# The last attention stage's weights loaded and squared during the graph layer, flags by transposes, VectorE and ScalarE work exchanged

**Profiler page.** How to read it: one execution, slowest core, us unless ns; L and a number is a source line. 1 busy time by engine, 2 the same in 40 slices (tenths; PEclk the granted TensorE clock), 3 DMA queues, 4 the chain that set the end, 5 groups by cost and what they waited for, 6 DMA issues and landing times. The chain is left out here.

```text
span 2293.1 us, 61373 instructions
## 1 busy us (share of the span) xinstructions
PE 2056.0 (90%) x26446; PEld 1358.4 (59%) x26446; DVE 2023.3 (88%) x2717; ACT 1409.4 (61%) x2188; POOL 931.0 (41%) x534
## 2 busy tenths in 40 slices
PE   6888878578687799999999999999999999998786
PEld 5655445345476466666666666666666666665564
DVE  7578876499657699999999999999999999999995
ACT  4422235499621467766767666776667676676774
POOL 2259960146400244444444444444444444432221
PEclk9999976588888799999999999999999999999998
DMA  3000000535101321021110211201210200123432
GB/s 127 1 1 0 0 0 1 101 58 76 30 1 18 85 53 37 22 57 39 43 43 31 52 35 39 53 25 39 53 44 30 57 30 30 34 57 65 71 66 47
DMA packets 176818, 94.73 MB, mean 41 GB/s; under 512 B 158552, under 2 KB 163864, under 8 KB 176432
## 3 DMA queue, kind: packets, MB, share of 16 engines
q1 hardware_dynamic: 176560, 90.94, 18.1%
HBM read 80.09 MB, written 10.83 MB: 40 GB/s over the span
## 5 line engine op out<-in xcount | busy, mean ns | idle before, releaser
L535 ACT ACTIVATE x_sb<-x_sb,hid_neg_max 128x1024 f32<-128x1024 f32 x576 | 661.6, 1153 | 286.6 <-DVE hid_neg_max L450 286.4
L459 DVE STREAM_TRANSPOSE hid_weights_t<-x_sb 128x1024 f32<-128x1024 f32 x576 | 710.0, 1233 | 2.7 <-ACT x_sb L535 2.3
L450 DVE CUSTOM_DVE_ANT_0 x_sb<-ps_score,adj_mask,row_scale 128x1024 f32<-128x1024 f32 x512 | 636.7, 1244 | 16.9 <-PE ps_score L318 15.9
L338 PE MATMUL ps_low<-hid_weights_t,hid_x_rep 32*64 32x256 f32 x18432 | 576.2, 383 | 11.7 <-ACT hid_share L565 11.3
L318 PE MATMUL ps_score<-hid_y_hi,hid_xs 128*128 128x512 f32 x1152 | 522.9, 454 | 32.4 <-DVE hid_neg_max L450 27.1
L338 PEld LDWEIGHTS ps_low<-hid_weights_t,hid_x_rep 32*64 32x64 f32 x18432 | 391.9, 132 | 171.0 <-issue 100.1
L318 PE MATMUL ps_score<-hid_y_lo,hid_xs 128*128 128x512 f32 x1152 | 458.1, 398 | 0.0
L645 POOL TENSOR_TENSOR hid_z<-hid_z,hid_inv_cols 128x1024 f32<-128x1024 f32 x64 | 194.0, 3031 | 552.5 <-ACT hid_z L543 552.5
L318 PEld LDWEIGHTS ps_score<-hid_y_hi,hid_xs 128*128 128x128 f32 x1152 | 217.7, 189 | 257.9 <-issue 155.2
L318 PEld LDWEIGHTS ps_score<-hid_y_lo,hid_xs 128*128 128x128 f32 x1152 | 219.2, 190 | 44.0 <-issue 15.0
L637 POOL TENSOR_TENSOR hid_y_wide<-hid_y_wide,hid_y_hi 128x1024 f32<-128x1024 f32 x64 | 153.8, 2403 | 194.3 <-ACT hid_y_wide L526 194.3
(11 more groups left out here) (363 smaller groups left out, 3059.6 us busy)
## 6 DMA issues: line engine op xcount, KB each, us to landing
hid_inv_cols<-hid_inv_rows SPq DMA_DIRECT2D x64, 512.0 KB, 3.7
hid_x_rep<-hid_row_space SPq DMA_DIRECT2D x64, 256.0 KB, 5.7
gat_x_rep<-gat_row_space SPq DMA_DIRECT2D x32, 256.0 KB, 5.7
gat_e_wide<-gat_e_space SPq DMA_DIRECT2D x8, 512.0 KB, 6.5
marks<-hid_mark_rows SPq DMA_DIRECT2D x8, 512.0 KB, 5.2
x_sb<-in_x SPq DMA_DIRECT2D x4, 512.0 KB, 5.8
hyp_neighbours<-in_adj SPq DMA_DIRECT2D x4, 512.0 KB, 6.6
edge_adj_high<-in_adj SPq DMA_DIRECT2D x4, 512.0 KB, 9.1
```

What stands on the lines that cost most here:

```text
L338: ins = pe.matmul(m.ps_low[c * F:(c + 1) * F, a, 0:NT * Q], x_rep[a * Q:(a + 1) * Q, batch_of(g) % 2, b, :], weights_t[a * Q:(a + 1) * Q, ...
L450: dve.tensor_tensor_reduce(ring[:, i % RING, :], m.ps_score[:, i % 2, :], mask, scale, HUGE, ALU.add, ALU.min, neg_max[:, g % 2, t:t + 1]) ...
L459: dve.transpose(weights_t[:, g % 2, :, t, :], ring[:, i % RING, :].rearrange("p (b j) -> p b j", j=Q)).then_inc(tile_turned, 1)
L535: act.activation(ring[:, i % RING, :], ring[:, i % RING, :], ACT.Exp, scale=-1.0, bias=neg_max[:, g % 2, t:t + 1], accum_out=row_sum[:, g ...
```

**Timings so far.**

- device time, median of 3 (range): 2296.45 us (2292.72 to 2299.33)
- profiled execution: time, span: 2295.11 us, 2293.1 us
- busy over the span: TensorE 90%, VectorE 88%, ScalarE 61%, GpSimd 41%
- granted TensorE clock, mean: 0.936
- graph layer, 626 to 739 us: TensorE 92.45 us, VectorE 75.74 us, ScalarE 27.13 us busy; granted clock 0.86
- start of last attention, 739 to 766 us: TensorE 14.53 us, VectorE 3.97 us, ScalarE 7.43 us, GpSimd 5.00 us busy; granted clock 0.56; DMA share 0.89
- last attention, from 766 us on: two thirds of the span

**Reference program.**

```python
# third layer ("graph layer"): two rounds of adj @ z @ w with relu
for i in range(L):
    h = jnp.einsum('mn,bnf->bmf', A, z)
    z = jnp.einsum('bmf,fg->bmg', h, weights[i])
    z = jax.nn.relu(z)
x = x + z
h = jnp.maximum(_layernorm(x, axis=-1), 0.0)
# fourth layer ("last attention"): 8 heads, then one output attention
def gat_layer(x, graph, W, b):
    h = x @ W
    s = jnp.einsum('bnd,bmd->bnm', h, h) * graph
    s = jnp.where(s == 0.0, NEG_INF, s)
    a = jax.nn.softmax(s, axis=2)
    return jnp.einsum('bnm,bmd->bnd', a, h) + b
```

**Patch.** Five parts. (1) The weights of the last attention are loaded, and the gram blocks made in one bank pair and split by one wide copy and one wide subtraction, at the graph layer's beginning; wh_t no longer shares the buffer weights_t. (2) In the tile loop VectorE only takes the reciprocal, and ScalarE scales each of tiles 0 to 6 with eight Relu activations; VectorE still finishes tile 7. (3) Flags and counts are turned by transposes in place of fp32 matmuls. (4) The first head's product is split by VectorE from the bank, with no copy by ScalarE. (5) The last attention's start issues no weight loads.

```diff
...
-            for place, src in w.loads:
-                sp.dma_start(place, src).then_inc(weights_loaded, 16)
             sp.dma_start(x_saved, m.x[:].rearrange("p t b f -> p (t b f)")).then_inc(x_copied, 16)
...
-            pe.wait_ge(weights_loaded, 16 * len(w.loads))
             pe.wait_ge(x_split, 2)
-            for h in range(HEADS):
-                if h > 1:
-                    pe.wait_ge(gram_split, h - 1)
-                w2 = wh_t[:, h, :, :].rearrange("p a f -> p (a f)")
-                pe.matmul(m.ps_low[:, h % 2, 0:P], w2, w2, start=True, stop=True).then_inc(gram_ready, 1)
-            pe.wait_ge(gram_split, HEADS)
             project(0)
...
             split_rows(0, 0)
             split_rows(0, 1)
-            for h in range(HEADS):
-                dve.wait_ge(gram_hi, h + 1)
-                dve.tensor_tensor(gram[1][:, h, :], m.ps_low[:, h % 2, 0:P], gram[0][:, h, :],
-                                  ALU.subtract).then_inc(gram_split, 1)
+            dve.wait_ge(y_hi, 1)
+            dve.tensor_tensor(y_wide[:], wide(y_banks(0)), y[0][0][:], ALU.subtract).then_inc(y_copied, 1)
+            dve.wait_ge(y_copied, 1)
+            dve.wait_ge(marks_loaded, 16)
+            dve.tensor_tensor(y[0][1][:], y_wide[:], m.marks[:], ALU.add).then_inc(y_split, 1)
             dve.wait_ge(x_copied, 16)
...
-            for h in range(HEADS):
-                act.wait_ge(gram_ready, h + 1)
-                act.copy(gram[0][:, h, :], m.ps_low[:, h % 2, 0:P]).then_inc(gram_hi, 1)
             round_y(0)
-            copy_y(0)
             round_y(1)
...
-            split_y(0)
             for g in range(UNITS + 2):
...
         @block.sync
         def _(sp):
+            for place, src in last.squares:
+                sp.dma_start(place, src).then_inc(squares_loaded, 16)
             sp.wait_ge(cleared, len(g.clear))
             for place, src in g.loads:
                 sp.dma_start(place, src).then_inc(weights_loaded, 16)
+            for place, src in last.loads:
+                sp.dma_start(place, src).then_inc(last_loaded, 16)
...
+            def square_weights():
+                pe.wait_ge(squares_loaded, 16 * len(last.squares))
+                for h in range(HEADS):
+                    w2 = last.wh_t[:, h, :, :].rearrange("p a f -> p (a f)")
+                    ins = pe.matmul(gram_bank[:, h * P:(h + 1) * P], w2, w2, start=True, stop=True)
+                ins.then_inc(gram_ready, 1)
...
+            square_weights()
             turn(0)
             project_first(0)
             for q in range(QB):
+                if q == 1:
+                    pe.wait_ge(gram_split, 1)
...
             for t in range(NT):
-                ins = pe.matmul(m.ps_score[0:B, 1, t * P:(t + 1) * P], zero[:, t, :], m.ident[:],
-                                start=True, stop=True)
+                ins = pe.transpose(m.ps_score[0:B, 1, t * P:(t + 1) * P], zero[:, t, :], m.ident[:])
...
             for t in range(NT):
-                ins = pe.matmul(m.ps_low[:, 0, t * B:(t + 1) * B], counts[:, t * P:(t + 1) * P],
-                                m.ident[0:B, 0:B], start=True, stop=True)
+                ins = pe.transpose(m.ps_low[:, 0, t * B:(t + 1) * B], counts[:, t * P:(t + 1) * P],
+                                   m.ident[0:B, 0:B])
...
+            def finish_tile(t):
+                act.wait_ge(inv_t_ready, t + 1)
+                for b in range(B):
+                    act.activation(m.h[:, t, b, :], m.h[:, t, b, :], ACT.Relu, scale=var_t[:, t, b:b + 1])
+
             square(0)
             root(0)
             square(1)
             copy_turned(0)
             round_first(0)
+            act.wait_ge(gram_ready, 1)
+            act.copy(last.gram[0][:].rearrange("p h c -> p (h c)"), gram_bank).then_inc(gram_hi, 1)
             root(1)
...
                 if t:
                     root_tile(t - 1)
+                    finish_tile(t - 1)
...
+            def invert_tile(t):
+                dve.wait_ge(std_t_ready, t + 1)
+                dve.reciprocal(var_t[:, t, :], var_t[:, t, :]).then_inc(inv_t_ready, 1)
...
             centre(2)
+            dve.wait_ge(gram_hi, 1)
+            gram_lo = last.gram[1][:].rearrange("p h c -> p (h c)")
+            dve.tensor_tensor(gram_lo, gram_bank, last.gram[0][:].rearrange("p h c -> p (h c)"),
+                              ALU.subtract).then_inc(gram_split, 1)
             bend(0, 0)
...
                 find_lives(t)
                 if t:
-                    finish_tile(t - 1)
+                    invert_tile(t - 1)
...
```

More of the change, by code:

```diff
@@ L71, in sem @@
             return nc.alloc_semaphore(f"{name}_{n}")
-        wh_t, wz, wo, bias, weights_t = w.wh_t, w.wz, w.wo, w.bias, w.weights_t
-        gram = split(nc, ctx, name + "_gram", [P, HEADS, P])
+        wz, wo, bias, gram = w.wz, w.wo, w.bias, w.gram
+        weights_t = sb("weights_t", [P, 2, NB, NT, Q])
         ring = m.x[:].rearrange("p (r t) b f -> p r (t b f)", r=RING)
@@ L103, in last_attention @@
         col_rows = nc.dram_tensor("hid_col_rows", (B, P, NT), BF16).ap()
-        gram_ready = sem("gram_ready")
-        gram_hi = sem("gram_hi")
-        gram_split = sem("gram_split")
         x_copied = sem("x_copied")
@@ L110, in last_attention @@
         out_rows_loaded = sem("out_rows_loaded")
-        weights_loaded = sem("weights_loaded")
         rows_saved = sem("rows_saved")
@@ L637, in split_y @@
                 pool.tensor_tensor(y_wide[:], y_wide[:], y[g % 2][0][:], ALU.subtract).then_inc(y_lo, 1)
-                pool.wait_ge(y_lo, g + 1)
+                pool.wait_ge(y_lo, g)
                 pool.tensor_tensor(y[g % 2][1][:], y_wide[:], m.marks[:], ALU.add).then_inc(y_split, 1)
@@ L700, with __init__ @@
 class Weights:
-    def __init__(self, nc, ctx, name):
-        self.nc, self.ctx, self.name, self.clear, self.loads = nc, ctx, name, [], []
+    def __init__(self, nc, ctx, name, side="left"):
+        self.nc, self.ctx, self.name, self.clear, self.loads, self.side = nc, ctx, name, [], [], side
     def buffer(self, n, shape):
-        return self.ctx.enter_context(self.nc.sbuf_tensor(f"{self.name}_{n}", shape, F32))
+        return self.ctx.enter_context(self.nc.sbuf_tensor(f"{self.name}_{n}", shape, F32, side=self.side))
     def load(self, place, src):
@@ L758, in graph_weights, with last_weights @@
     return g
[L761 to L765, removed]
+def last_weights(nc, ctx, own, d):
+    g = Weights(nc, ctx, "hid", "right")
+    g.wh_t = own.enter_context(nc.sbuf_tensor("hid_wh_t", [P, HEADS, 2, F], F32))
+    g.gram = split(nc, ctx, "hid_gram", [P, HEADS, P], "right")
+    g.squares = [(g.wh_t[:, :, k, :], d["wh_t"].rearrange("h d f -> d h f")) for k in range(2)]
     g.wz = g.buffer("wz", [P, HEADS, HID])
@@ L769, in last_weights @@
     for k in range(2):
-        g.load(g.wh_t[:, :, k, :], d["wh_t"].rearrange("h d f -> d h f"))
         g.load(g.wz[k * F:(k + 1) * F, :, :], d["L3_gnn_Wh"].rearrange("h f d -> f h d"))
@@ L774, in last_weights, with graph_layer @@
     return g
-def graph_layer(nc, m, g):
+def graph_layer(nc, m, g, last):
     QB = B // 2
@@ L810, in graph_layer @@
         mixed, mix_bent = sem("mixed"), sem("mix_bent")
+        last_loaded, squares_loaded = sem("last_loaded"), sem("squares_loaded")
+        gram_bank = m.ps_low[:, 2:4, :].rearrange("p a n -> p (a n)")
+        gram_ready, gram_hi, gram_split = sem("gram_ready"), sem("gram_hi"), sem("gram_split")
         summed, x_added = sem("summed"), sem("x_added")
@@ L813, in graph_layer @@
             sem("centred_t"), sem("squared_t"), sem("var_t_ready"), sem("std_t_ready"))
-        lives_ready, flags_ready = sem("lives_ready"), sem("flags_ready")
+        lives_ready, flags_ready, inv_t_ready = sem("lives_ready"), sem("flags_ready"), sem("inv_t_ready")
         counted, counts_taken, counts_turned, marked = (
@@ L936, in _ @@
             count(NT - 1)
+            pe.wait_ge(last_loaded, 16 * len(last.loads))
             pe.wait_ge(flags_ready, 1)
             for t in range(NT):
-                ins = pe.matmul(m.ps_score[0:B, 1, t * P:(t + 1) * P], zero[:, t, :], m.ident[:],
-                                start=True, stop=True)
+                ins = pe.transpose(m.ps_score[0:B, 1, t * P:(t + 1) * P], zero[:, t, :], m.ident[:])
             ins.then_inc(marked, 1)
@@ L2608, in four_layers @@
             with fresh_semaphores(nc), ExitStack() as own:
-                graph_layer(nc, m, graph_weights(nc, own, d))
-        with fresh_semaphores(nc), ExitStack() as own:
-            g = last_weights(nc, own, d)
+                g = last_weights(nc, ctx, own, d)
+                graph_layer(nc, m, graph_weights(nc, own, d), g)
+        with fresh_semaphores(nc):
             x_saved = nc.dram_tensor("x_saved", (P, NT * B * F), F32).ap()
```

**Forecast.** The prediction took the handover as a serial chain with no engine full, and VectorE and ScalarE as bounding the last attention's loop. Its terms, -11.5 - 4 - 3.4 + 2.5, gave about -16.5 us: 2280 us, range 2273 to 2288.

**Effect.** The edit saved 1.0% of the run time.

The changed kernel takes 2272.05 us (median of 4, 2270.87 to 2274.75) against 2296.83 us (median of 4, 2292.72 to 2299.33): ratio 0.9896, 95% interval 0.9881 to 0.9910. It is 24.8 us faster where 16.5 us were forecast; 2280 us with a range of 2273 to 2288 us missed it by 1 us at the fast end.

The account below looks back on a forecast made before the run.

Parts of the forecast that it names:

- The handover's sum: Between graph layer and last attention: without weight loads and gram, first scores at 752 instead of 763.5 us, gain 11.5 us.
- the load of the marks: In the handover: issued earlier but queued behind 2 MB of saved x, landing at 750 to 751 us, scores at 752.
- The price of the gram work at the graph layer's start: Gram blocks push the first transposes by 2 us; wide copy and subtraction add perhaps 0.5; cost 2.5 us.
- The tile loop: Graph layer's end: seven scalings of about 0.61 us leave VectorE; TensorE at 4.1 us a tile then bounds; gain about 4 us.
- Flags and counts: On TensorE at the graph layer's end: transposes replace 16 instructions of 3.58 us each group, saving 1.7 us each, 3.4 together.
- The rival: Tile loop: Relu and Sqrt reload ScalarE's table, sixteen loads of 1.28 us, +20 us, ending at 2300 us; no separate chance given.
- The last attention's loop: Behind the handover, bound by VectorE and ScalarE: begins when the first scores are there and keeps its pace, change 0.

**Why the forecast had the direction and the places right and the size too small.**

Forecast were 2280 us, 16.5 us less than before; measured were 2272.05 us, 24.8 us less. The main cause of the gain is the handover between the graph layer and the last attention. It lasted 26.6 us from its first matmul to the first masked score tile and lasts 12.7 us now, 13.9 of the 23.9 us between the two traces. There no engine was full; each step waited for the one before, so whatever left the chain left the time. With the weight loads and the gram work (the products of each head's weights) put back alone, the kernel took 2285.41 us against 2297.78 us of before, so about half of the gain goes with them; its five times spread over 11 us, and by the stretches of its trace 10.6 us go. To the first scores it was 24.4 us before, 21.0 us with that part undone, 16.2 us with the loads early and only the gram work late, and 11.4 us in the changed kernel: 3.4 us for the split by VectorE in place of GpSimd, 4.8 us for the weights' landing, 4.8 us for the gram blocks. The first of these is steady: from the projection to the scores it is 8.9 us in the three traces with GpSimd's split and 5.7 us in the two where VectorE splits and the gram work comes late. The weights' landing is not: in two further runs of the old handover the projection started at 16.6 us and not at 15.4 us, and the handover took 27.8 us.

**The handover's sum** was to give 11.5 us to the first scores and gave 13.0 us. It said that the arithmetic would be done 10.4 us after the handover's first matmul, and that the load of the marks (the flags of empty rows, read back from memory), queued with the 2 MB of saved x, would end last. That was right; but the landing was put 11 to 12 us after the first matmul, with the scores at 12.8 us, and it came at 10.0 us, with the scores at 11.4 us. This term was mis-sized: the load took 8.1 us from its issue, without the weights ahead of it, and not the 10.5 us of before. VectorE waited 0.6 us for it. With the flags and counts turned by fp32 matmuls again, the projection ran at the full clock and was done early; there VectorE waited 1.8 us for the marks, and the scores came no earlier than at 11.2 us. A further 0.9 us lies between the first score matmul and the first masked tile (2.2 us before, 1.35 us after), as the granted clock happened to stand at its upper level; in two other runs with the same handover the whole stretch took 13.4 and 13.5 us, so this bit is luck.

**The price of the gram work at the graph layer's start** is the step that failed. It was put at 2.5 us, 2.0 of them because it pushes the first transposes. (By the 0.3 us an instruction that the forecast used the push would have been 2.6 us; the 16 instructions took 3.8 us.) The transposes were pushed, by 1.5 us, at no cost: ScalarE, busy with its squares, starts its copy of the turned rows 10.7 us after the layer's start in either kernel. The forecast did not look for slack behind the pushed instruction. And what the forecast lacked altogether is the granted clock. TensorE used to be idle for 14.6 us there, and its first projection ran at the lower of the clock's two levels (0.50, 1.2 GHz), 16 instructions in 3.79 us; behind the gram work it runs at the upper one (2.4 GHz), in 2.05 us, and the mixing starts 0.9 us earlier instead of 2.5 us later, with 0.4 us more inside the mixing stretch, where the clock is 1.00 against 0.98. The kernel before with 8 needless matmuls in the same place showed the same 2.05 us and the same 14.3 us from start to mixing (15.2 us before); with 16 of them at once, and TensorE idle for 3.5 us before the projection, it took 3.44 us and nothing was gained. The Trainium skill says of this clock, in "TensorE: Matmul & The Clock Gate", Part 1, that "the default state is throttled, and activity releases the throttle"; these runs agree (0.50 in the stretch before, 0.64 after). In all this step is off by 3.8 of the 8.3 us that were missing (2.5 us forecast as a cost, 1.3 us measured as a gain); the handover makes 2.4 us, the two terms below 0.6 and 0.5 us, and the last 1 us lies between medians and traces and outside these stretches.

**The tile loop** was to give 4 us, as VectorE's chain sets its pace and would hand it to TensorE at 4.1 us a tile. It gave 4.6 us. With the scaling back on VectorE the loop took 37.20 us again, equal to before, though the early gram work was there. The size was a little off: from the first of the eight sums to the last it is 3.9 us less (behind the first interval, 3.6 us in both kernels, 4.7 us each became 3.9 to 4.0 us for three tiles and 4.1 us for the rest), and behind the last sum one more scaling is gone from the way to the flags, 0.8 us with its gaps.

**Flags and counts** were to give 3.4 us, as eight transposes would need 1.7 us less than 16 fp32 instructions in each group (the rows behind it, 3.58 and 1.97 us, give 1.6 us and 3.2 together), and gave 3.9 us. The cause holds, but neither size does. At the lower level the flags went from 3.58 to 1.85 us and the counts from 3.58 to 1.02 us, more than half; against that the counts now wait for ScalarE, which scales a tile first. And the price of the passes depends on the clock: with the fp32 matmuls put back in the changed kernel the stretch is 5.6 us and not 8.5 us, since both groups ran at the upper level, in 1.9 us each. With the clock at 0.50 the transposes are worth 4.0 us (8.50 to 4.50 us, with the old tile loop); the fp32 matmuls at the upper level come within 0.9 us of what the transposes take near the lower one. And the level here differs between runs of the same instructions: the kernel before with 8 needless matmuls at the graph layer's start took 6.5 us for this stretch, clock 0.76. What decides it is not shown.

**The rival**, reloads of ScalarE's table at each change between Sqrt and Relu, did not come: eight Relu activations take 2.0 us and no load stands among them.

The last attention's loop is the same in both kernels (1527.3 and 1527.4 us). What is not settled is the last microsecond: the medians differ by 24.8 us, the traces by 23.9 us, and the interval of the ratio spans 6.7 us.

**What to carry to other kernels.**

In a handover between stages, list the chain once without the part that is to go, and look for the load that ends last next: it sets the new floor. Before pricing work moved into an idle stretch, check two things in the rows: what the pushed instruction's consumer was waiting for, and what the granted clock was for the work behind; filling an idle stretch can come at a negative price if it ends just before the real work. Before a change of time in a stretch of small matmuls is put down to an edit, read the granted clock there: the flags and counts of one kernel took 8.5 us in one run, and 6.5 us in another whose edit lay elsewhere.

**What the runs showed of the hardware.**

- The same 16 fp32 instructions on TensorE took 3.58 us at a granted clock of 0.50 and 1.91 to 1.95 us at 1.00. The code around them does not settle the level. With the old tile loop TensorE had waited 4.0 to 4.1 us before the last counting matmuls in each of four traces; the stretch of flags and counts then stood at 0.50 in three of them and at 0.76 in one. With the shorter loop the wait was 3.1 us, and the stretch stood at 0.93 in one run and at 0.50 to 0.55 in three.
- Eight fp32 transposes of 128x128 took 1.97 us at the lower level and 1.09 us when they came 1.2 us behind needless matmuls: transposes have both speeds too.
- The counts, an 8x1024 tile turned in eight pieces, took 3.58 us by fp32 matmuls and 1.02 us by transposes, both at 0.50.
- The load of the marks took 10.5 us from issue to landing behind the weights and the saved x (8.8 to 9.2 us in three other runs with late weights), and 7.8 to 8.1 us in the four with early weights.
